# Shared expert inside the routing stage, wide routed rows, and an expert stage that writes the output

**Profiler page.** How to read it: one execution, slowest core, us unless ns; L and a number is a source line. 1 busy time by engine, 2 the same in 40 slices (tenths; PEclk the granted TensorE clock), 3 DMA queues, 4 the chain that set the end, 5 groups by cost and what they waited for, 6 DMA issues and landing times. The chain is left out here.

```text
span 1179.5 us, 25714 instructions
## 1 busy us (share of the span) xinstructions
PE 899.2 (76%) x6840; PEld 588.8 (50%) x6841; DVE 736.5 (62%) x2322; ACT 554.9 (47%) x1241; POOL 688.8 (58%) x959
## 2 busy tenths in 40 slices
PE   4577666379999999999999745564349999989884
PEld 1155544246666666666666535454225555554442
DVE  5347888536777777777777636777724444436776
ACT  6425544326566666666666515665314444432110
POOL 6257777657788788887888524777600000007885
PEclk9667876559999999999999755655569999999998
DMA  5000000043444444444444255652242222212222
GB/s 151 20 10 1 1 0 0 1 125 102 133 117 137 138 128 116 130 137 134 123 125 137 77 181 166 199 176 91 72 114 70 68 70 69 68 52 68 74 72 70
DMA packets 135349, 109.80 MB, mean 93 GB/s; under 512 B 14721, under 2 KB 126722, under 8 KB 135298
## 3 DMA queue, kind: packets, MB, share of 16 engines
q1 hardware_dynamic: 112050, 88.65, 26.2%
q10 hardware_dynamic: 19152, 12.17, 3.3%
q0 software_dynamic: 4096, 8.40, 2.5%
HBM read 29.46 MB, written 16.78 MB: 39 GB/s over the span
## 5 line engine op out<-in xcount | busy, mean ns | idle before, releaser
L757 ACT COPY second_sb<-s_ps 128x768 f32<-128x768 f32 x256 | 204.2, 798 | 119.7 <-PE s_ps L642 118.4
L708 DVE TENSOR_TENSOR prod<-s_ps,second_sb 128x768 f32<-128x768 f32 x256 | 232.9, 949 | 13.2 <-ACT second_sb L757 13.2
L1401 POOL DMA_INDIRECT f_routed<-expert_results,f_place_at x64 | 68.5, 1071 | 227.0 <-DVE f_place_at L1357 209.7
L739 POOL TENSOR_SCALAR_AFFINE_SELECT prod<-prod 128x512 f32<-128x512 f32 x256 | 162.4, 634 | 42.8 <-DVE prod L708 40.5
L700 DVE TENSOR_TENSOR rot_parts<-job_ps,rot_table 128x512 f32<-128x512 f32 x128 | 88.5, 692 | 126.2 <-PE job_ps L625 126.2
L625 PE MATMUL job_ps<-n_sb,wproj 128*128 (+1 forms) x512 | 154.8, 427 | 9.1 <-DVE rot_parts L700 8.2
L642 PE MATMUL s_ps<-queries,keys 32*128 32x256 f32 (+1 forms) x2048 | 148.1, 308 | 10.7 <-ACT second_sb L757 7.5
L642 PEld LDWEIGHTS s_ps<-queries,keys 32*128 32x128 f32 x2048 | 106.8, 190 | 84.9 <-ACT second_sb L757 69.1
L730 POOL TENSOR_TENSOR rot<-rot_parts 128x256 f32<-128x256 f32 x128 | 93.6, 731 | 63.7 <-DVE rot_parts L700 63.7
L655 PE MATMUL yT_ps<-prod,vpad 128*32 128x256 f32 (+1 forms) x2048 | 115.0, 344 | 12.7 <-POOL prod L739 12.7
L625 PEld LDWEIGHTS job_ps<-n_sb,wproj 128*128 128x128 f32 x512 | 92.2, 200 | 32.1 <-DVE rot_parts L700 13.4
(11 more groups left out here) (179 smaller groups left out, 1577.0 us busy)
## 6 DMA issues: line engine op xcount, KB each, us to landing
queries<-split SPq DMA_DIRECT2D x192, 128.0 KB, 2.4
keys<-split SPq DMA_DIRECT2D x192, 128.0 KB, 2.4
xs<-expert_rows SPq DMA_DIRECT2D x95, 64.0 KB, 1.8
expert_results<-res ACTq DMA_DIRECT2D x95, 64.0 KB, 1.6
x_sb<-in_L_attn_x SPq DMA_DIRECT2D x16, 256.0 KB, 2.8
xT<-n_sb SPq DMA_DIRECT2D x16, 256.0 KB, 2.4
yT<-n_sb SPq DMA_DIRECT2D x16, 256.0 KB, 2.4
w<-in_routed_gate SPq DMA_DIRECT2D x16, 256.0 KB
```

The costliest lines, as they stand in the source:

```text
L708: dve.tensor_tensor(prod[:, (k // 2) % 2, 2 * (k % 2):2 * (k % 2) + 2, 0:TRI], s1_ps[k % 2][:, :, 0:TRI], second[:, k % 2, :, :], ALU.mult ...
L739: pool.affine_select(tile, tile, pattern=[[0, 2 * J], [1, P]], compare_op=ALU.is_ge, fill=0.0, base=0, channel_multiplier=-1).then_inc(mas ...
L757: act.copy(second[:, k % 2, :, :], s2_ps[:, :, 0:TRI]).then_inc(second_out, 1)
L1401: pool.indirect_dma_start(out=routed[:, par, k * D:(k + 1) * D], out_offset=None, in_=results[:, :], in_offset=bass.IndirectOffsetOnAxis(a ...
```

**Timings so far.**

| engine | busy us | share of the span |
|---|---|---|
| PE (TensorE matmul) | 899.2 | 76% |
| DVE (VectorE) | 736.5 | 62% |
| POOL (GpSimd) | 688.8 | 58% |
| ACT (ScalarE) | 554.9 | 47% |

**Task.**

```python
def _L1_ffn_ref(hidden_states, gate_w, shared_gate_w, shared_up_w, shared_down_w, routed_gate_w, routed_up_w, routed_down_w):
    ...
    x = hidden_states.reshape(-1, h)
    shared_out = _swiglu(x, shared_gate_w, shared_up_w, shared_down_w)
    logits = x @ gate_w
    topk_ids = jnp.argmax(logits, axis=-1)
    topk_val = jnp.max(logits, axis=-1)
    scores = jax.nn.sigmoid(topk_val)[:, None]
    xs = x * scores
    ...
    order = jnp.argsort(topk_ids)
    sorted_x = xs[order]
    g = _grouped_mm(sorted_x, routed_gate_w, tokens_per_expert)
    u = _grouped_mm(sorted_x, routed_up_w, tokens_per_expert)
    d = _grouped_mm(jax.nn.silu(g) * u, routed_down_w, tokens_per_expert)
    inv = jnp.argsort(order)
    routed_out = d[inv]
    return (shared_out + routed_out).reshape(b, s, h)
...
x = x + _layernorm(_L1_attn_ref(_layernorm(x, axis=-1), ...), axis=-1)
x = x + _layernorm(_L1_ffn_ref(_layernorm(x, axis=-1), ...), axis=-1)
```

**Change tried.** The final stage is removed. The shared expert moves into the routing stage, which becomes a pipeline of eight steps; its gate and up results have one PSUM buffer each, `g_ps` and `u_ps`, used for both halves of the hidden width, and silu is made of a sigmoid and two multiplications on VectorE. The addition to the stream moves from VectorE to GpSimd. The arg-max is made of reductions and comparisons in place of `max` and `max_index`. A routed row now has 259 values: the shared result, the stream, a scale, a shift and the token number. The experts' regions lie in pairs that grow towards each other. The expert stage has 96 tiles and a ring of 16 row buffers; for each tile it scales the row, computes the expert, adds the shared part, normalises, adds the stream, and scatters finished rows to the output with one indirect DMA of GpSimd.

```diff
-            phase_route(nc, io, x_sb, n_sb, ident, minus_half, passed, weights, onehots, ranks, rows, tables, bases, result_rows)
-            phase_experts(nc, io, ident, passed, weights, shared, rows, results, tables)
-            phase_shared_and_sum(nc, io, x_sb, n_sb, minus_half, passed, shared, result_rows, results)
+            phase_route(nc, io, x_sb, n_sb, ident, minus_half, passed, weights, rows, tables)
+            phase_experts(nc, io, ident, minus_half, passed, weights, rows, tables)
...
-        OUT, ADD, MEASURE, LOGITS, CHOOSE, PLACE = 0, 1, 2, 3, 4, 5
-        SKEW = PLACE
+        OUT, MEASURE_Z, ADD, MEASURE, LOGITS, CHOOSE, PLACE, SCATTER = 0, 1, 2, 3, 4, 5, 6, 7
+        SKEW = SCATTER
...
+                def gate_up(i):
+                    u = t - CHOOSE
+                    wait(pe, hid_done, 2 * u + i)
+                    pe.matmul(g_ps[:, :], lhsT=shared_w13[:, 0, i * P:(i + 1) * P], rhs=n4T[:, q, :], start=True, stop=True)
+                    pe.matmul(u_ps[:, :], lhsT=shared_w13[:, 1, i * P:(i + 1) * P], rhs=n4T[:, q, :], start=True, stop=True).then_inc(gu_done, 1)
...
+                    pe.wait_ge(hid_done, 2 * u + 2)
+                    wait(pe, shared_out, u)
+                    for k in range(TILES):
+                        for i in range(2):
+                            last = pe.matmul(s_ps[:, k * D:(k + 1) * D], lhsT=shared_hidT[:, i, k * P:(k + 1) * P], rhs=shared_w2[:, i, :],
+                                             start=(i == 0), stop=(i == 1))
+                    last.then_inc(shared_done, 1)
+                if lo <= CHOOSE <= hi:
+                    gate_up(0)
                 if lo == OUT:
...
+                def up_times_sig(i):
+                    dve.wait_ge(sig_done, 2 * c + i + 1)
+                    dve.tensor_tensor(up_part[:, :], u_ps[:, :], gate_sig[:, :], ALU.mult).then_inc(part_done, 1)
+                def hidden(i):
+                    if i == 0:
+                        wait(dve, shared_done, c)
+                    dve.wait_ge(part_done, 2 * c + i + 1)
+                    dve.tensor_tensor(shared_hidT[:, i, :], g_ps[:, :], up_part[:, :], ALU.mult).then_inc(hid_done, 1)
...
+                    up_times_sig(0)
...
+                    hidden(0)
...
+                    up_times_sig(1)
...
+                    hidden(1)
...
+                    pool.indirect_dma_start(out=rows[:, :], out_offset=bass.IndirectOffsetOnAxis(ap=place_at[:, q, k:k + 1], axis=0),
+                                            in_=packed[:, q, k, :], in_offset=None).then_inc(scattered[q], 16)
...
+                    pool.tensor_tensor(x_sb[:, unit_cols(u)], x_sb[:, unit_cols(u)], z_n[:, :], ALU.add).then_inc(x3_done, 1)
...
+                def activate(i):
+                    u = t - CHOOSE
+                    wait(act, part_done, 2 * u + i)
+                    act.wait_ge(gu_done, 2 * u + i + 1)
+                    act.activation(gate_sig[:, :], g_ps[:, :], ACT.Sigmoid).then_inc(sig_done, 1)
...
+                    act.copy(packed[:, par, :, 0:D], by_tile(s_ps[:, :]))
+                    act.copy(packed[:, par, :, D:2 * D], by_tile(x_sb[:, unit_cols(u)])).then_inc(shared_out, 1)
...
-        AHEAD = 4
+        SLOTS, STORES, HELD = 16, 8, 4
...
+        SCALE, ROWS_T, GATE_UP, HIDDEN_T, DOWN, BOTH, NORM, SUM, STORE = 0, 1, 2, 4, 5, 6, 9, 10, 11
+        SKEW = STORE
...
+                if at(t - slot):
+                    wait_apart(sp, stored[slot % STORES], (t - slot) * (16 // STORES) - (0 if slot >= STORES else 16), passed)
+                sp.dma_start(taken[:, slot, :], rows[bass.ds(first_row, P), :]).then_inc(taken_in[slot], 16)
...
+                if lo <= BOTH <= hi:
+                    u = t - BOTH
+                    wait(dve, normed, u - HELD + 1)
+                    dve.wait_ge(taken_in[both_slot], (u - both_slot) * (16 // SLOTS) + 16)
+                    dve.wait_ge(res_done, u + 1)
+                    dve.tensor_tensor(both[:, held, :], res_ps[par][:, :], taken[:, both_slot, 0:D], ALU.add).then_inc(both_done, 1)
...
+                    dve.bn_stats(stats[:, held, :], both[:, held, :]).then_inc(counted, 1)
...
+                    dve.tensor_tensor(final[:, store, :], final[:, store, :], taken[:, sum_slot, D:2 * D], ALU.add).then_inc(summed, 1)
...
+                    dve.bn_aggr(moments[:, held, :], stats[:, held, :]).then_inc(measured, 1)
...
+                if lo <= STORE <= hi:
+                    wait_apart(pool, summed, t - STORE + 1, passed)
+                    wait_apart(pool, taken_in[store_slot], (t - STORE - store_slot) * (16 // SLOTS) + 16, passed)
+                    pool.indirect_dma_start(out=out, out_offset=bass.IndirectOffsetOnAxis(ap=taken[:, store_slot, TOKEN_AT:TOKEN_AT + 1].bitcast(U32), axis=0),
+                                            in_=final[:, store_slot % STORES, :], in_offset=None,
+                                            bounds_check=TOKENS - 1, oob_is_err=False).then_inc(stored[store_slot % STORES], 16)
+                if lo <= BOTH <= hi and both_slot % 2 == 1:
+                    u = t - BOTH
+                    pair = slice(both_slot % HELD - 1, both_slot % HELD + 1)
+                    wait_apart(pool, measured, u + 1, passed)
+                    wait_apart(pool, normed, u - HELD + 1, passed)
+                    pool.tensor_scalar(rstd[:, pair], moments[:, pair, 1], EPS, None, ALU.add)
+                    pool.tensor_scalar(shift[:, pair], moments[:, pair, 0], -1.0, None, ALU.mult).then_inc(var_eps, 2)
+                    pool.wait_ge(var_eps, u + 1)
+                    pool.tensor_tensor(rstd[:, pair], rstd[:, pair], minus_half[:, 0:2], ALU.pow).then_inc(powed, 2)
+                    pool.wait_ge(powed, u + 1)
+                    pool.tensor_tensor(shift[:, pair], shift[:, pair], rstd[:, pair], ALU.mult).then_inc(rescaled, 2)
...
+                if lo == SCALE:
+                    wait(act, xsT_done, t - 1)
+                    act.wait_ge(taken_in[slot], (t - slot) * (16 // SLOTS) + 16)
+                    act.activation(scaled[:, par, :], taken[:, slot, D:2 * D], ACT.Identity,
+                                   bias=taken[:, slot, SHIFT_AT:SHIFT_AT + 1], scale=taken[:, slot, SCALE_AT:SCALE_AT + 1]).then_inc(scaled_done, 1)
+                if lo <= NORM <= hi:
+                    u = t - NORM
+                    if at(u - norm_slot % STORES):
+                        act.wait_ge(stored[norm_slot % STORES], (u - norm_slot % STORES) * (16 // STORES))
+                    act.wait_ge(rescaled, u - norm_slot % 2 + 2)
+                    act.activation(final[:, norm_slot % STORES, :], both[:, held, :], ACT.Identity,
+                                   bias=shift[:, held:held + 1], scale=rstd[:, held:held + 1]).then_inc(normed, 1)
```

More of the change, by code:

```diff
@@ L779, with phase_route @@
 TOKENS = B * T
-ROOM = TOKENS + P
-NT = TOKENS // P + NE - 1
+ROOM = TOKENS + 2 * P
+NROWS = NE // 2 * ROOM
+NT = TOKENS // P + NE
 ALL_TILES = TOKENS // P
-def phase_route(nc, io, x_sb, n_sb, ident, minus_half, passed, weights, onehots, ranks, rows, tables, bases, result_rows):
+NO_TOKEN = 1 << 20
+def phase_route(nc, io, x_sb, n_sb, ident, minus_half, passed, weights, rows, tables):
     from contextlib import ExitStack
@@ L808, in phase_route @@
         numbers = sb("numbers", [P, TILES, NE])
+        ahead = sb("ahead", [P, TILES, NE])
         region = sb("region", [P, NE])
+        way = sb("way", [P, NE])
         line = sb("line", [P, 4])
         earlier = sb("earlier", [P, NE, NE])
-        zeros = sb("zeros", [P, D])
-        base_of = sb("base_of", [P, ALL_TILES])
-        result_row = sb("result_row", [P, ALL_TILES])
+        token = sb("token", [P, ALL_TILES], I32)
+        blank = sb("blank", [P, ROW], I32)
+        shared_w13 = sb("shared_w13", [P, 2, I])
+        shared_w2 = sb("shared_w2", [P, 2, D])
         norms = norm_buffers(nc, ctx, "d_norms", 2)
         yT = sb("yT", [P, 2, W])
-        z_n = sb("z_n", [P, 2, W])
-        n4 = sb("n4", [P, 2, W])
+        z_n = sb("z_n", [P, W])
+        n4 = sb("n4", [P, W])
         n4T = sb("n4T", [P, 2, W])
[L820 to L823, removed]
+        top = sb("top", [P, 2, TILES])
+        is_top = sb("is_top", [P, TILES, NE])
+        nearest = sb("nearest", [P, TILES, NE])
+        chosen = sb("chosen", [P, TILES])
         onehot = sb("onehot", [P, 2, TILES, NE], BF16)
@@ L828, in phase_route @@
         picked = sb("picked", [P, TILES, NE])
-        rank = sb("rank", [P, 2, TILES])
-        place = sb("place", [P, 2, TILES])
+        rank = sb("rank", [P, TILES])
+        down = sb("down", [P, TILES])
+        region_of = sb("region_of", [P, TILES])
+        start_of = sb("start_of", [P, 2, TILES])
+        way_of = sb("way_of", [P, 2, TILES])
+        way_rank = sb("way_rank", [P, TILES])
         place_at = sb("place_at", [P, 2, TILES], U32)
         score = sb("score", [P, 2, TILES])
-        scaled = sb("scaled", [P, 2, W])
```

(110 more changed lines are left out.)

444 lines of the change are left out of this document (157 added, 287 removed).

**Forecast.** Routing was taken as bound by a PSUM-buffer ring, the experts by GpSimd: 933 us to routing's end, 25 for tables and tails, 226 for experts make 1184 us; with a clock somewhat below full, 1187 us, range 1143 to 1235.

**After the run.** Run time went up by 3.9%.

The changed kernel takes 1227.42 us (median of 4 runs, 1222.15 to 1228.51) against 1180.34 us: a ratio of 1.039, 95% interval 1.036 to 1.0419. The profiled execution took 1222.15 us, the fastest of the four; its span is 1220.3 us. The trace by 20 us windows, of the kernel after, answers to the earlier trace rows: routing, the writing of the tails, two of experts, the end.

A forecast was written before the change was run, and what follows sets the result against it.

The forecast's parts named there:

- The growth of routing and experts eats the 122 us: Whole kernel: longer routing and expert stages use up the about 122 us saved by removing the final stage.
- A ring through one pair of PSUM buffers sets routing's turn: Routing: single-buffered `g_ps` and `u_ps` make each half wait for the previous products; 12.5 to 14 us a turn.
- the 2 to 4 us for small VectorE operations and semaphores: Routing: allowance for small steps and waits between the matmuls, products and sigmoids, within the estimated 12.5 to 14 us turn.
- the forecast's 7.7: Routing of the kernel before: some 7.7 us a turn, from sixteen projections between about 695 and 820 us.
- The feared clock of 0.6: Routing, slower case: a clock of 0.6, as before, stretches a turn to 17 us and the kernel to about 1245 us.
- Tails and tables add 25 us: Between routing's end near 933 us and the experts: tables and tails add 25 us.
- GpSimd makes a tile take 2.2 us: Experts: indirect DMA of 1.07 us, 0.23 of issue and small operations make 2.2 us a tile, against 1.95 before.
- The four small operations: Experts, GpSimd: half of four small operations counted for each tile, some 0.9 us.
- 15 us for fill and drain: Experts: filling and draining the stage adds 15 us to the 211 us of 96 tiles.
- the conditions given for a faster kernel: Full clock and 11.5 us a turn in routing, TensorE-bound experts at 2.0 us a tile: 1140 us; faster 0.42.

**Why the prediction was right in direction and low in size.**

The forecast was slower, 1187 us in a range of 1143 to 1235. The kernel became slower, and 1227.4 us lies in the range, near its top. The main cause of the slowdown is the pace of the expert stage, which took over the last stage's sums, norms and stores: it lost 78.2 us between its first and last gate matmul (178.9 to 257.1 us). Routing, which took over the shared expert, lost 48.4 us and the tails 8.7, while the removed stage gave back 95.4 us.

Two limits hold the expert stage: the order of ScalarE's steps, and GpSimd's scatter of the output. With both taken away (ScalarE's scaling ahead of the silu, and a plain store in place of the scatter) the kernel took 1178.4 us, 49 us less and level with the kernel before (ratio 0.9991, 0.9972 to 1.0009). That it came out level is a coincidence of sums. The two limits are worth 29.8 us of the stage's 78.2 (257.1 to 227.3 us) and 19.7 us of the kernel's end (32.5 to 12.8 us). The other 48.4 us stay even then: inside a pass tiles come at 2.02 to 2.15 us, against 1.64 to 1.71 before, while TensorE waits for VectorE's sums. About 39 of the 48 us are this pace, by an estimate from these figures (95 times 0.41 us); the rest are the stops and the slow tiles behind them.

- **"The growth of routing and experts eats the 122 us": right as a sum, with the shares the other way round.** Routing's 48.4 us, the tails' 8.7 and the experts' 78.2 make 135 us, against 95.4 us saved. The forecast had most of it in routing, which was to end at 933 us (its last scatter started at 850.7 before), and only some 26 us in the experts' tiles (211 us, against 185 by its 1.95 us a tile).
- **A ring through one pair of PSUM buffers sets routing's turn: right, but mis-sized.** I gave 12.5 to 14 us a turn; the trace has 10.39 us (a sigmoid starts at 791.04 and again at 801.43 us). The sum of the two gate and up pairs, the down projection, four products and two sigmoids was 10.3 us already, and in the trace these steps follow one another round the whole turn. The term that failed is the 2 to 4 us for small VectorE operations and semaphores: the gaps between the steps are some 0.7 us in all. The ring is not far above the next limit: without the shared expert's work a turn still took 9.7 us (at a granted clock of 0.53), and before it was 8.4 us in the middle (the forecast's 7.7 is a mean that takes in the faster ends). Routing ended near 900 us instead of 933 us. The feared clock of 0.6 did not come; with TensorE busy 15.7 of 20 us the granted clock was 1.00.
- **Tails and tables add 25 us: nearly right.** From the last scatter to the first load there are 27.2 us, against 18.5 before. The rows written as tails are 129.5 KB instead of 64 KB each; the DMA engines were busy 0.93 of the window from 900 to 920 us.
- **GpSimd makes a tile take 2.2 us: a limit, mis-sized, and not the only one.** It needs 2.44 us: the issue idle before an indirect DMA is 0.30 and 0.74 us in turn, 0.52 us on average, where I took 0.23 from the old gather. The four small operations cost 0.9 us a tile, as estimated. When ScalarE's scaling was put ahead of the silu, the kernel took 1207.1 us, and the tiles in the second half of each pass fell into this pace, 4.89 us for two.
- **The step that was missing: ScalarE's order closes a ring, and TensorE stops at each pass.** I compared the sums of each engine's work and did not follow the order of the steps in one turn. The scaling of the next row stood behind a silu that waits for the gate, and the gate stands behind the transpose of a scaled row: 2.37 us a tile, with TensorE waiting only 0.2 us in each. It held the pace even with a plain store in place of GpSimd's scatter: that kernel took 1207.5 us, with 256.6 us from first to last gate. A stop of 4.2 to 4.4 us in each pass of 16 and the slow tiles behind it add about 6 us a pass: from the down matmul at 1014.12 to that at 1058.17 us there are 44.05 us, and 16 x 2.365 are 37.8. The stop is the loading of 19 expert numbers into TensorE's registers, one instruction of 4.61 us. In the kernel before the stops were shorter and more frequent and cost less a tile: TensorE idle 0.65 us in four tiles there, 4.35 us in 16 here. New here is also the fall of the clock behind the longer stop (granted 0.50 in the first 2.4 us): with passes of 4 tiles in TensorE's loop alone the stops were 1.44 us each, the clock stayed full, and the kernel took 1218.6 us, 8.8 less.
- **15 us for fill and drain: too little.** From the last gate matmul to the end there are 32.5 us, because GpSimd still works off tiles at 4.88 us for two and then stands 7.9 us in a closing DRAIN. With a plain store in place of its scatter it was 12.8 us.

The two errors had opposite signs: routing and tails together came out 31.7 us earlier than forecast (first row load at 926.35 us, not 958), the expert stage took 294 us, not 226. So it is in part luck that the time fell inside the range. Of the conditions given for a faster kernel (a full clock in routing, a turn of 11.5 us, 2.0 us a tile in the experts), the first two were met; the third was not, with 2.7 us a tile. The loads of the wide rows did not hold the experts: between 960 and 1185 us the trace has no engine that waits for one.

The Trainium skill, "Runtime: NRT & Kernel Launch", section "Instruction fetch mechanics", states about 200 ns a register for the loading of registers, even in bulk. The loads here come from SBUF, and the trace agrees in size: 4.61 us for 19 numbers and, with passes of 4, 1.70 us for 7, 0.24 us each. In the kernel before, 7 numbers took 1.06 us, 0.15 us each.

What stays open: how much of the remaining 14 us of routing belongs to the wide rows, to the addition on GpSimd or to the deeper pipeline. Without the shared expert's work in routing the kernel took 1190.4 us, 37.0 less, and routing's last scatter started 34 us earlier; but that run also lowered TensorE's clock, so this is not a pure price of that work. Open too is how much of the 48.4 us that the experts keep without the two limits is due to VectorE's sums: no run changes them.

**What to carry to other kernels.**

Before work is moved into a pipelined stage, follow one item through the order in which each engine issues its steps, not only through each engine's sum: a step that depends on nothing in this turn belongs ahead of one that waits for another engine. When two limits lie within a few per cent of each other (2.37 and 2.44 us here), removing either shows a part of the gain (20.4 and 19.9 us), and only the run without both shows their price (49.0 us). Batching register loads for a longer pass gathers the stops into one: in 16 tiles it was 4.35 us here against four of 1.44 us, less in sum, but the clock fell behind the long one, and the kernel with the four short ones was 8.8 us faster.

**What was not expected of the hardware.**

From the start of the last indirect DMA of GpSimd to the end of the span there were 10.5 us in all four kernels that end with one (the change; the scaling ahead of the silu; passes of 4 tiles in TensorE's loop; routing without the shared expert: 1209.8 to 1220.3, 1194.0 to 1204.5, 1211.4 to 1221.9 and 1176.5 to 1186.9 us), though the median landing of such a DMA is 2.2 us by the trace. From the last plain store of ScalarE it was 2.2 us in both kernels that have it. What fills the time is an instruction of GpSimd at the end of its program, a DRAIN: 7.90 us in each of the four, 0.05 us in the two with a plain store. Here it is for the change and for the kernel with a plain store in place of the scatter:

```profile
L1224 POOLq DRAIN  x1: 7901/7901/7901, 1212.1 to 1212.1; - x1
...
L1224 POOLq DRAIN  x1: 52/52/52, 1200.4 to 1200.4; - x1
```

So about 8 us of what the plain store gained are this instruction, and not work on rows. What it waits for the traces do not show. The kernel before has one of 6.39 us at its end, but there it runs beside the last output stores.
